# Routed weights spread by products, sums taken in halves, three heads' stacks fetched first, and causal masks by GpSimd's selection

## The diff under test

In the router, the first routed expert's weight no longer passes through the table: TensorE multiplies its broadcast column by the identity into PSUM, and VectorE copies that to SBUF. The other weights are turned in two products instead of eight. The loads of the experts' weights are issued ahead of the table's store, and the first projection ahead of the router's. At the end of the expert phase the residual is added before the last pair, and each half of the tokens is summed when its own products are done.

In the second attention, constants are set earlier, in the expert phase; three heads are fetched first (two before); the row transfers are issued by GpSimd instead of SyncE; the turned scores have no mask product, and GpSimd's `affine_select` zeroes the exponentials above the diagonal, for which the value products wait; and the first half of the last output product is issued before the last value products.

```diff
     def store_weights(self, sp):
-        sp.wait_ge(self.copied.sem, self.copied.at(2))
-        sp.dma_start(self.w_table[0:EXPERTS, :], self.wT[:, :]).then_inc(self.stored.sem, 16)
+        sp.wait_ge(self.copied.sem, self.copied.at(1))
+        sp.dma_start(self.w_table[0:EXPERTS, :].rearrange("(k e) (t n) -> (e t) k n", ...), self.wT[:, :, :])
...
+    def spread_first(self, pe):
+        pe.wait_ge(self.weighted.sem, self.weighted.at(1))
         for t in range(TILES):
-            ins = pe.transpose(self.turned_ps[t // 4][0:EXPERTS, ...], self.wnorm[:, t, :], self.c.ident[:, :])
+            ins = pe.matmul(self.spread_ps[t // 4][:, t % 4 * P:(t % 4 + 1) * P],
+                            self.wnorm[:, 0, t:t + 1].broadcast_to([P, P]), self.c.ident[:, :], start=True, stop=True)
...
+    def take_spread(self, dve, half, weight):
+        dve.wait_ge(self.spread.sem, self.spread.at(half + 1))
+        dve.tensor_copy(weight[:, half * 512:(half + 1) * 512], self.spread_ps[half][:, :])
...
             def _(sp):
                 router.store_ones(sp)
-                load(sp, 0, 0, shared=True)
+                load_weight(sp, 0, 0, shared=True)
+                load_expert(sp, 2, 0)
                 router.store_weights(sp)
-                load(sp, 1, 1)
+                load_weight(sp, 2, 0)
+                load_expert(sp, 3, 1)
+                load_weight(sp, 3, 1)
...
             def _(pe):
+                project(pe, 0, 0, 0)
                 router.project(pe)
-                project(pe, 0, 0, 0)
                 project(pe, 0, 1, 0)
-                router.turn(pe)
...
                     project(pe, e + 1, 0, 1)
+                    if first:
+                        router.spread_first(pe)
+                        router.turn(pe)
+                        pe.wait_ge(router.copied.sem, router.copied.at(1))
                     down(pe, e, 0, 0, first)
...
             def _(dve):
+                dve.tensor_tensor(c.x[:, :, :], c.x[:, :, :], y[:, :, :], ALU.add).then_inc(y_added.sem, 1)
                 pair(EXPERTS - 2, last=True)
                 multiply(dve, EXPERTS, 1)
                 inner_lo(dve, EXPERTS, 1)
-                dve.tensor_tensor(c.x[:, :, :], c.x[:, :, :], y[:, :, :], ALU.add).then_inc(y_added.sem, 1)
                 dve.wait_ge(y_added.sem, y_added.at(1))
-                dve.wait_ge(down_done.sem, down_done.at(2 * EXPERTS + 2))
                 for n in range(4):
+                    dve.wait_ge(down_done.sem, down_done.at(2 * EXPERTS + n // 2 + 1))
...
         def rescore(pe, u, kt):
-            pe.matmul(T[kt % 2][:, 0:SEQ - q0], ks[...], qs[...], start=True, stop=False, ...)
-            pe.matmul(T[kt % 2][...], mask16[:, :], eye16[:, :], start=False, stop=True, ...).then_inc(rescored.sem, 1)
+            pe.matmul(T[kt % 2][:, 0:SEQ - q0], ks[...], qs[...], start=True, stop=True).then_inc(rescored.sem, 1)
...
+        def select(pool, u, kt):
+            pool.wait_ge(exped.sem, exped.at(QT * u + kt + 1))
+            block = prob_part(u, kt, kt, kt + 1)
+            pool.affine_select(out=block, in_=block, pattern=[[1, P]], compare_op=ALU.is_ge, fill=0.0, base=0,
+                               channel_multiplier=-1).then_inc(selected.sem, 1)
...
         def values(pe, u, kt):
             if kt == 0:
-                pe.wait_ge(exped.sem, exped.at(QT * (u + 1)))
+                pe.wait_ge(selected.sem, selected.at(QT * (u + 1)))
...
             def _(sp):
-                    fetch_stack(sp, 0, 0, slice(0, 2), which, stack_in[0])
+                    fetch_stack(sp, 0, 0, slice(0, MHA_LEAD), which, stack_in[0])
...
-                for u in range(MHA_UNITS):
-                    place_rows(sp, u)
...
             def _(pe):
                 for u in range(MHA_LEAD):
                     for i in range(QT):
                         scores(pe, u, i)
-                for u in range(MHA_LEAD - 1):
-                    turn_shift(pe, u)
+                    if u >= 1:
+                        turn_shift(pe, u - 1)
...
             def _(pool):
-                for u in range(MHA_UNITS):
-                    split_shift(pool, u)
+                for u in range(MHA_LEAD - 1):
+                    split_shift(pool, u)
+                    place_rows(pool, u)
+                for u in range(MHA_UNITS):
+                    for t in range(QT):
+                        if t == 1 and u + MHA_LEAD - 1 < MHA_UNITS:
+                            split_shift(pool, u + MHA_LEAD - 1)
+                        if t == 3 and u + MHA_LEAD - 1 < MHA_UNITS:
+                            place_rows(pool, u + MHA_LEAD - 1)
+                        select(pool, u, t)
```

More of the change, by code:

```diff
@@ L1549, with __init__ @@
 class Router:
-    def __init__(self, c, ctx, name, w_table, first, logits, turned_ps):
+    def __init__(self, c, ctx, name, w_table, first, logits, turned_ps, spread_ps):
         sb = lambda n, s: c.sb(ctx, f"{name}_{n}", s)
         sem = lambda n: c.sem(ctx, f"{name}_{n}")
-        self.c, self.w_table, self.first, self.logits, self.turned_ps = c, w_table, first, logits, turned_ps
-        self.score, self.biased, self.rest, self.chosen, self.wsel, self.wnorm = [sb(n, [P, TILES, EXPERTS]) for n in (
-            "score", "biased", "rest", "chosen", "wsel", "wnorm")]
+        self.c, self.w_table, self.first = c, w_table, first
+        self.logits, self.turned_ps, self.spread_ps = logits, turned_ps, spread_ps
+        self.score, self.biased, self.rest, self.chosen, self.wsel = [sb(n, [P, TILES, EXPERTS]) for n in (
+            "score", "biased", "rest", "chosen", "wsel")]
+        self.wnorm = sb("wnorm", [P, EXPERTS, TILES])
         self.best = sb("best", [P, TILES, 8])
         self.total, self.inv = sb("total", [P, TILES]), sb("inv", [P, TILES])
-        self.wT, self.ones = sb("wT", [EXPERTS, TOK]), sb("ones", [1, TOK])
+        self.wT, self.ones = sb("wT", [P, EXPERTS * TILES // P, P]), sb("ones", [1, TOK])
         (self.logit, self.scored, self.bias_added, self.topped, self.replaced, self.marked, self.picked, self.summed,
-         self.inverted, self.weighted, self.turned, self.copied, self.one, self.one_stored, self.stored) = [
+         self.inverted, self.weighted, self.spread, self.spread_taken, self.turned, self.copied, self.one,
+         self.one_stored, self.stored) = [
             sem(n) for n in ("logit", "scored", "bias_added", "topped", "replaced", "marked", "picked", "summed",
-                             "inverted", "weighted", "turned", "copied", "one", "one_stored", "stored")]
+                             "inverted", "weighted", "spread", "spread_taken", "turned", "copied", "one", "one_stored",
+                             "stored")]
     def store_ones(self, sp):
@@ L1612, in choose @@
         dve.wait_ge(self.inverted.sem, self.inverted.at(1))
-        dve.tensor_tensor(self.wnorm[:, :, :], self.wsel[:, :, :],
+        dve.tensor_tensor(self.wnorm[:, :, :].rearrange("p e t -> p t e"), self.wsel[:, :, :],
                           self.inv[:, :].unsqueeze(2).broadcast_to([P, TILES, EXPERTS]), ALU.mult
                           ).then_inc(self.weighted.sem, 1)
+    def spread_first(self, pe):
+        pe.wait_ge(self.weighted.sem, self.weighted.at(1))
+        for t in range(TILES):
+            ins = pe.matmul(self.spread_ps[t // 4][:, t % 4 * P:(t % 4 + 1) * P],
+                            self.wnorm[:, 0, t:t + 1].broadcast_to([P, P]), self.c.ident[:, :], start=True, stop=True)
+            if t % 4 == 3:
+                ins.then_inc(self.spread.sem, 1)
+    def take_spread(self, dve, half, weight):
+        dve.wait_ge(self.spread.sem, self.spread.at(half + 1))
+        dve.tensor_copy(weight[:, half * 512:(half + 1) * 512], self.spread_ps[half][:, :]).then_inc(self.spread_taken.sem, 1)
     def turn(self, pe):
         pe.wait_ge(self.weighted.sem, self.weighted.at(1))
[L1619 to L1623, removed]
+        columns = self.wnorm[:, :, :].rearrange("p e t -> p (e t)")
+        for k in range(EXPERTS * TILES // P):
+            ins = pe.transpose(self.turned_ps[:, k * P:(k + 1) * P], columns[:, k * P:(k + 1) * P], self.c.ident[:, :])
+        ins.then_inc(self.turned.sem, 1)
     def take(self, dve):
-        for n in range(2):
-            dve.wait_ge(self.turned.sem, self.turned.at(n + 1))
-            dve.tensor_copy(self.wT[:, n * 512:(n + 1) * 512], self.turned_ps[n][0:EXPERTS, :]).then_inc(self.copied.sem, 1)
+        dve.wait_ge(self.turned.sem, self.turned.at(1))
+        dve.tensor_copy(self.wT[:, :, :].rearrange("p k n -> p (k n)"), self.turned_ps[:, 0:EXPERTS * TILES]).then_inc(self.copied.sem, 1)
 def expert_phase(c, name, w_table, y, first, mha=None):
@@ L1659, in expert_phase, with load_expert, load_weight @@
         y_added, summed = sem("y_added"), sem("summed")
-        router = Router(c, ctx, f"{name}r", w_table, first, acc[0], acc[2:4])
+        router = Router(c, ctx, f"{name}r", w_table, first, acc[0], acc[1], acc[2:4])
```

(131 more changed lines are left out.)

8 lines of the change are left out of this document (3 added, 5 removed).

## The program it belongs to

```python
x = x + mla(layernorm(x))            # 2 x 512 tokens, 256 wide
x = x + ffn(layernorm(x))            # grouped attention of 32 heads, then 32 routed experts
x = x + mha(layernorm(x))            # 16 heads of 16 columns, causal
x = x + ffn(layernorm(x))            # the same weights again

def mha(x):
    att = q @ k.T / sqrt(16) + triu(lowest, k=1)
    return (softmax(att) @ v) merged over heads @ Wo.T

def experts(t):                       # second half of ffn
    s = sigmoid(t @ Wr); idx = top_k(s + expert_bias, 8)
    w = s at idx, divided by its sum; wfull = w scattered to [tokens, 32]
    act = silu(t @ Wg[e]) * (t @ Wu[e])
    return sum over e of (act * wfull[:, e]) @ Wd[e] + shared expert
```

## The kernel as it stood

| what | us |
|---|---|
| median of 3 runs (2528.32 to 2530.54) | 2529.68 |
| profiled execution, its own time | 2524.38 |
| profiled execution, its span | 2522.6 |
| PE busy | 2344.7 (93%) |
| DVE busy | 1763.8 (70%) |
| ACT busy | 1479.3 (59%) |
| POOL busy | 1271.4 (50%) |
| first expert phase, first product of the router to last sum | 1108 to 1409 |
| second attention, tables loaded to last sum | 1409 to 1625 |

### Its profile

One profiled execution on the slowest core, in us unless ns is written; L12 is line 12 of the kernel. 1 busy time (PEld: TensorE's weight loads), 2 busy tenths in 40 slices (PEclk: granted clock), 3 DMA queues, 4 the chain that ended last, 5 costly groups with the idle time before them and its releaser, 6 DMA issues. The chain is left out here.

```text
span 2522.6 us, 46309 instructions
## 1 busy us (share of the span) xinstructions
PE 2344.7 (93%) x14104; PEld 1974.3 (78%) x14104; DVE 1763.8 (70%) x3685; ACT 1479.3 (59%) x3531; POOL 1271.4 (50%) x1329
## 2 busy tenths in 40 slices
PE   5899999969999999979999699879999999979998
PEld 2688888748888888868888466568888888778887
DVE  5788888768888888855555534478888888655555
ACT  2566666557777777733333245477878787533333
POOL 1666666448767676513333200167767676413332
PEclk8999999989999999989999799899999999989999
DMA  1000000010000000013333241100101000023332
GB/s 37 11 14 9 10 14 9 6 44 24 22 18 18 18 14 12 1 55 114 110 108 110 77 112 28 39 14 20 31 6 30 6 24 1 1 91 108 110 108 83
DMA packets 107781, 105.11 MB, mean 42 GB/s; under 512 B 12662, under 2 KB 91558, under 8 KB 107624
## 3 DMA queue, kind: packets, MB, share of 16 engines
q1 hardware_dynamic: 107624, 103.16, 13.4%
HBM read 95.12 MB, written 7.87 MB: 41 GB/s over the span
## 5 line engine op out<-in xcount | busy, mean ns | idle before, releaser
L286 POOL TENSOR_TENSOR f1g_prob<-f1g_prob,f1g_rinv 128x128 f32<-128x128 f32 (+3 forms) x256 | 230.5, 900 | 135.0 <-DVE f1g_rinv L279 129.8
L286 POOL TENSOR_TENSOR f0g_prob<-f0g_prob,f0g_rinv 128x128 f32<-128x128 f32 (+3 forms) x256 | 230.5, 901 | 134.6 <-DVE f0g_rinv L279 128.9
L1732 POOL TENSOR_TENSOR f1e_scaled<-f1e_gate,f1e_weight 128x512 f32<-128x512 f32 x66 | 85.4, 1293 | 231.9 <-ACT f1e_gate L1719 225.8
L286 POOL TENSOR_TENSOR a_prob<-a_prob,a_rinv 128x512 f32<-128x512 f32 x128 | 133.2, 1041 | 130.6 <-DVE a_rinv L279 127.7
L1732 POOL TENSOR_TENSOR f0e_scaled<-f0e_gate,f0e_weight 128x512 f32<-128x512 f32 x66 | 85.6, 1297 | 218.7 <-ACT f0e_gate L1719 163.4
L307 ACT CAST f0g_pt_hi<-f0g_T 128x128 fp32r<-128x128 f32 (+3 forms) x256 | 109.4, 428 | 90.3 <-PE f0g_T L293 90.0
L307 ACT CAST f1g_pt_hi<-f1g_T 128x128 fp32r<-128x128 f32 (+3 forms) x256 | 109.4, 428 | 86.6 <-PE f1g_T L293 86.0
L263 DVE TENSOR_REDUCE f0g_negmax<-f0g_S 128x1 f32<-128x128 f32 (+3 forms) x256 | 124.0, 484 | 44.9 <-PE f0g_S L258 44.8
L263 DVE TENSOR_REDUCE f1g_negmax<-f1g_S 128x1 f32<-128x128 f32 (+3 forms) x256 | 124.0, 484 | 43.6 <-PE f1g_S L258 43.4
L273 ACT ACTIVATE f1g_prob<-f1g_S,f1g_negmax 128x128 f32<-128x128 f32 (+3 forms) x256 | 136.1, 532 | 29.0 <-DVE f1g_negmax L263 25.6
L273 ACT ACTIVATE f0g_prob<-f0g_S,f0g_negmax 128x128 f32<-128x128 f32 (+3 forms) x256 | 136.1, 531 | 25.0 <-DVE f0g_negmax L263 21.5
(11 more groups left out here) (554 smaller groups left out, 9258.6 us busy)
## 6 DMA issues: line engine op xcount, KB each, us to landing
f0e_weight<-w_table SPq DMA_DIRECT2D x33, 512.0 KB, 3.5
f1e_weight<-w_table SPq DMA_DIRECT2D x33, 512.0 KB, 3.6
hT<-in_L_ffn_Wo SPq DMA_DIRECT2D x64, 128.0 KB, 2.1
f0g_wq_raw<-in_L_ffn_Wq SPq DMA_DIRECT2D x32, 128.0 KB, 2.3
f0m_raw<-in_L_ffn_Wg SPq DMA_DIRECT2D x32, 128.0 KB, 2.1
f0m_raw<-in_L_ffn_Wu SPq DMA_DIRECT2D x32, 128.0 KB, 2.2
f0m_raw<-in_L_ffn_Wd SPq DMA_DIRECT2D x32, 128.0 KB, 2.2
stacks<-b_d_hi SPq DMA_DIRECT2D x16, 256.0 KB
```

What stands on the lines that cost most here:

```text
L286: pool.tensor_tensor(part, part, self.rinv[:, n].broadcast_to([P, w]), ALU.mult).then_inc(self.normed.sem, 1)
L1732: pool.tensor_tensor(scaled[half][:, :], gate[half][:, :], weight[slot][:, half * 512:half * 512 + 512], ALU.mult).then_inc(weighed.sem, 1)
```

## Forecast, written ahead of the run

TensorE, never idle in the second attention's loop, was to give way there to a longer GpSimd chain, plus 4 us; waits and sums taken off the path elsewhere gave minus 18: 2530 - 14 = 2516 us, range 2502 to 2538.

## On the chip

The edit hardly moved the run time (-0.37%).

The changed kernel takes 2519.86 us (median of 6 runs, 2518.34 to 2522.74) against 2530.11 us of the kernel before (6 runs): ratio 0.9963, 95% interval 0.995 to 0.9975, or 10 us faster. The profiled execution took 2518.73 us, its span is 2517.0 us.

The account below looks back on a forecast made before the run.

Parts of the forecast that it names:

- Expert phases: Both expert phases: weights loaded earlier save 6 us, the residual's sum moved off the ends about 3 and 1.5 us.
- The starts: Expert phases' starts: weights loaded ahead of the router's table end a 4.6 us wait and its like, 6 us saved.
- The ends: Expert phases' ends: the 3.37 us sum no longer stands between last product and four others, about 3 and 1.5 us saved.
- Start of the second attention: Before its loop: early rows end a 4.2 us wait, three heads fetched at once a 2.4 us wait; 6 us saved.
- Its end: End of the second attention: splitting the output product saves 1 to 2 us.
- GpSimd's chain in the loop: Value products wait for selection, two row transfers, fourth selection; with the full pair about 5.0 us a head, 13 us more.
- the slots of 0.07 us: Second attention's loop: each turned mask product occupies 0.07 us of TensorE; dropping all 128 is worth about 8 us.
- the loop at plus 4 us: Second attention's loop: between 13 us more with the full pair and some 5 us gained with half; counted plus 4.
- The prediction's way to slower: Row transfer pair on GpSimd costs twice SyncE's 1.19 us, head about 6.1 us, time about 2557 us; slower 0.25.

## Afterwards

### Why the prediction was right in direction and range, and which of its steps missed

**Main cause.** The kernel became 10 us faster because of the two expert phases: with their edits alone, the old kernel took 2516.77 instead of 2529.41 us, 12.6 us less. The edits of the second attention are together a loss by the traces, 215.1 instead of 210.9 us, as an earlier start and a shorter end are outweighed by a longer loop over its 32 units (one head of one sequence each). The runs alone do not show this loss: 12.6 and 10 us lie within each other's intervals.

**Expert phases: the prediction gave 10.5 us, the traces show 10.4, in part by luck.** The starts, counted at 6 us, gave 3.7 and 2.7 us up to the same product of the sixth expert: moving the weight loads ahead ended a wait of 4.6 us, but the first projection then waited 5.6 us for its split weights where the router's products had waited 3.8. The ends, counted at 4.5 us, gave 4.0 and 1.7 us. Two things were not counted, and they cancel. The constants for the second attention also left the first end, worth about 1.7 us (the phase is 308.2 us long with the experts' edits alone, 306.5 with everything changed): a VectorE operation on 4 columns, which the next norm waits for, took 1.86 us while GpSimd set such a constant and 0.17 us without it. And the residual's sum was taken as free once it stood elsewhere, but in each phase the stretch that holds it became 0.9 us longer (224.7 to 225.6 us in the first). TensorE now waits 0.6 and 0.7 us there for VectorE's split weights; that the sum delays them was not tried by itself.

**Start of the second attention: 6 us predicted, 3.6 measured** from the phase's first product to its first turned scores. The first scores start 0.9 us later with three heads in the fetch than with two, and 2.6 us of the 4.2 us wait for rows stay. **Its end: 1 to 2 us predicted** for the split output product, 2.3 measured, with everything else that changed there.

**GpSimd's chain in the loop: right for one unit, not for the sum.** The prediction said that the value products would wait for a selection, the pair of row transfers and another selection, and that with the full price of the pair (1.19 us on SyncE) a unit would be about 5.0 us. The pair costs 1.05 us on GpSimd, a selection 0.30 us, and the unit is 4.87 us. But it took all 32 units for 4.57 us long before the change. Only ten of the thirty in the loop were. Those with a further job for TensorE, 5.01 us and more, became 0.15 to 0.2 us shorter: the job covers most of the chain (TensorE waits about 0.1 us for the selection there, not 0.53) and the masks are gone. With the waits for rows out of the way, the loop without its first unit was 1.0 us longer than before, where 0.30 us in each unit would be near 10. With the fourth selection moved ahead of the pair the units fell to 4.36 and 4.80 us. Against the 4.57 and 5.01 us of before, that is the worth of the masks, about 0.2 us a unit, or 7 us in all, near the 8 us that the slots of 0.07 us gave.

**The step that failed: the loop at plus 4 us.** It came out at plus 9.0 us (150.7 to 159.7), and what was missing is the row transfers' path. The prediction let the transfers' move to GpSimd cost only issue time. In the trace most rows land 1.6 us after their issue, but those issued just behind a fetch of stacks take more than 7 us, and TensorE stood still twice in the loop, 2.4 and 2.3 us. Behind the second wait its granted clock was 0.73 for a unit, which took 6.43 us instead of 4.87. With the second sequence's fetches cut to an eighth, the other heads left out, the rows at the second of these waits landed in 1.6 instead of 7.4 us, both waits went, the clock stayed at 1.00 there and the loop fell by 6.1 us, to 153.6: 2.9 us above before. That this is close to the 4 that were counted is luck: 1.9 of the 2.9 us are in the first unit, which took 7.87 us at a granted clock of 0.72 instead of 5.96 at 1.00, and no term of the prediction stood for that. The Trainium skill says in "DMA: Bandwidth & Descriptors", section "Issuing engines are not separate DMA queues", that DMAs of all issuing engines run on the same 16 DMA engines and interleave. The trace agrees: rows issued by GpSimd landed in 7.4 us beside SyncE's full fetch and in 1.6 us beside the small one.

The same fetches ran before the change too, without a wait for rows in the loop. Then SyncE issued a unit's rows (1502.17) ahead of the fetch that the same event released (1503.47); now the fetch goes first (1494.42 against 1495.25, starts in the two traces), as SyncE no longer has the rows to issue. With the rows from the third unit on back on SyncE, in the old order, 0.6 us of wait was left at these fetches. Whether the order or the issuing engine makes the difference was not separated.

**Two causes that hide each other.** Moving the selection ahead of the transfers shortened the units but left the kernel at 2518.07 us, since the rows, issued later in the unit, were waited for 12.3 us instead of 7.3. With small fetches alone it took 2514.42 us, with both 2505.69 us. Without the selections, masks back on TensorE, it took 2517.83 us: the loop is 3.7 us shorter there by the trace, less than the runs' spread can show. With the transfers from the third unit on issued by SyncE it took 2512.95 us.

**The prediction's way to slower** was a pair on GpSimd at twice SyncE's price. It did not come: 1.05 against 1.19 us. Its 2557 us are also a little below its own terms: a unit of 6.1 instead of 4.57 us is 49 us more in 32 units, and with the 18 us taken off that gives 2561.

**Still open.** The medians differ by 10 us, the touched stages of the two traces by 6. The profiled execution of before was 5.7 us faster than its median, so that part of the difference lies in the spread of single executions; which stages carry it was not traced. Nor was it tried where else the fetches could be issued so that the rows miss them.

### What to carry to other kernels

When work moves to an in-order queue, write down the whole chain on that queue that the next product waits for, and put what the product needs ahead of what only a later unit needs. A small transfer on the way of a dependency has to be timed against the large ones that are in flight with it, not by its issue or its median landing. And where two causes feed one loop, undoing one can show nothing: undo both together before either is called free.

### What the runs showed of the hardware that was not expected

GpSimd issues these row transfers slightly faster than SyncE (535 ns each against 573, the medians) and selects 128 x 128 elements in about 0.3 us. The two groups after the change (count, then busy us and mean ns of one):

```profile
L2242 POOL TENSOR_SCALAR_AFFINE_SELECT b_prob<-b_prob 128x128 f32<-128x128 f32 x128 | 37.9, 296 | 89.3 <-ACT b_prob L2235 88.9
L2214 POOL DMA_DIRECT2D b_qs<-b_rows x64 | 34.0, 535 | 3.7 <-ACT b_rows L2207 3.6
```

The pair of transfers keeps the next selection waiting while it is issued (1581.21 to 1582.27 in the steady unit above).

A VectorE operation of 0.17 us took 1.86 us beside GpSimd's setting of 2048 columns to a constant, and ended with it. The kernel before shows it too (1.85 beside 1.79 us).

TensorE's clock fell again after it had risen, in the first expert phase: stretches after the change, with busy time of each engine and, third from the end, the granted clock:

```profile
1110.80:1116.10 5.30, 5.30 (x13) 4.14 (x14) 0.88 (x2) 0.95 (x1) 0.00 (x0) 0.50 0.52 174
1116.10:1120.00 3.90, 3.90 (x34) 3.90 (x32) 0.96 (x2) 1.50 (x3) 1.26 (x1) 0.89 0.00 0
1120.00:1123.70 3.70, 3.70 (x12) 2.89 (x12) 2.70 (x26) 2.67 (x3) 0.00 (x0) 0.55 0.00 0
1123.70:1130.00 6.30, 5.79 (x34) 4.69 (x32) 4.98 (x18) 2.01 (x4) 2.11 (x2) 0.99 0.02 4
```

After 5.3 us of projection at 1.2 GHz (0.50) the clock rose to 2.4 GHz during the router's products of 32 columns (0.89 on average), and was back near 1.2 GHz (0.55) in the projection behind them, although the records show TensorE busy throughout. In the second expert phase it stayed at 1.00 through the same products (2224.0 to 2234.0).

The second attention's loop paid for the clock twice, in its first unit and behind the second wait for rows:

```profile
1450.07:1458.12 8.05, 8.01 (x27) 4.87 (x28) 1.67 (x3) 2.08 (x6) 2.51 (x8) 0.70 0.67 144
1539.70:1546.13 6.43, 6.33 (x27) 3.73 (x25) 1.89 (x5) 2.65 (x7) 2.53 (x8) 0.73 0.44 93
```

The first unit had a granted clock of 0.70 and took 8.05 us, where before, at 1.00, it took 5.96 us; ahead of it TensorE had been busy 4.48 of 5.57 us, before 4.50 of 4.50. With the masks back on TensorE it was busy 4.40 of 4.40 us ahead of this unit, which then had 1.00 and took 7.91 us, 1.75 of them a wait for rows. The other unit took 6.43 us where its like at 1.00 take 4.87; ahead of it TensorE had been busy 4.36 of 6.69 us. Behind the first wait for rows the clock stayed at 1.00.
